# B of a fused Mamba and expert layer in three bf16 parts on 96 partitions, in place of two fp32r parts on 64

### What is the reference?

```python
def _mamba(x, in_proj_w, conv_w, conv_b, x_proj_w, dt_proj_w, dt_proj_b, A_log, D_param, out_proj_w):
    ...
    xc = jax.nn.silu(xc)
    dbl = jnp.einsum('btd,ed->bte', xc, x_proj_w)
    dt = dbl[..., :DT_RANK]
    Bmat = dbl[..., DT_RANK:DT_RANK + D_STATE]
    Cmat = dbl[..., DT_RANK + D_STATE:]
    delta = jax.nn.softplus(jnp.einsum('btr,dr->btd', dt, dt_proj_w) + dt_proj_b)
    A = -jnp.exp(A_log)
    dA = jnp.exp(delta[..., None] * A)
    dBx = delta[..., None] * Bmat[:, :, None, :] * xc[..., None]

    def step(h, inp):
        dA_t, dBx_t, C_t = inp
        h = h * dA_t + dBx_t
        y = jnp.einsum('bdn,bn->bd', h, C_t)
        return (h, y)
    ...
```

### What was edited?

B is split into three bf16 parts of 32 rows each, on 96 partitions, and the broadcasts multiply bf16 by bf16. ScalarE's copy rounds the product to bf16 on 96 partitions; VectorE subtracts and keeps the remainder in fp32 (`resid`) on 96 partitions; at slot 10 ScalarE rounds the remainder twice, to partitions 64 to 95 of a scratch tile (`midp`) and to partitions 32 to 63 of `bc`; at slot 11 VectorE subtracts `midp` from the remainder and writes the third part. The PSUM bank of the product is free after the first subtraction, as before. `midp` shares its space with `crow`, from which C is stored. The fp32r selecting matrix and its copy go, and ScalarE's wait for the previous broadcasts (`B_mm`) goes.

```diff
@@ -92,7 +91,6 @@
         sel = sb("sel", [BCP, 2 * NS], BF16)
-        selr = sb("selr", [BCR, NS], FP32R)
@@ -106,7 +104,7 @@
-        bc = sb("bc", [BCR, 2 * T], FP32R)
+        bc = sb("bc", [BCP, 2 * T], BF16)
@@ -117,7 +115,10 @@
-        crow = sb("crow", [2 * NS, T])
+        resid = sb("resid", [BCP, T])
+        mid32 = sb("mid32", [BCP, T])
+        crow = mid32[0:2 * NS, :]
+        midp = mid32[:, :].bitcast(BF16)[:, 0:T]
@@ -311,7 +312,7 @@
             turns = [("t3", (1,), EXPERT, 1, x3T_done, 1, 1), ("out", (2,), MIDDLE, 1, x1_done, 1, 1),
                      ("delta", (3,), FRONT, 0, delta_read, 1, 1), ("router", (4,), EXPERT, 1, rlog_done, 1, 1),
                      ("z", (5,), FRONT, 0, zs_done, 1, 1), ("t2", (6,), MIDDLE, 1, x2T_done, 1, 1),
-                     ("bc", (7,), FRONT, 0, bc_done, 1, 1), ("h0", (7,), MIDDLE, 1, hid_done, HF, 1),
+                     ("bc", (7,), FRONT, 0, resid_done, 1, 1), ("h0", (7,), MIDDLE, 1, hid_done, HF, 1),
                      ("h1", (8,), MIDDLE, 1, hid_done, HF, 2), ("h2", (9,), MIDDLE, 1, hid_done, HF, 3),
                      ("h3", (10,), MIDDLE, 0, hid_done, HF, 4), ("ffn", FFN_AT, MIDDLE, 1, res_done, 1, 1),
                      ("t1", (12,), NORMS, 0, xnfull_done, 1, 1), ("conv", CONV_AT, NORMS, 0, xc_done, 1, 1)]
@@ -387,7 +388,7 @@
                         last = nc.tensor.matmul(wide(pg, b), zw[w][:, :], xnT[a][:, KC - 1:KC - 1 + length(b)], start=(k == 0), stop=(k == 2))
                     last.then_inc(z_mm, 1)
                 elif name == "bc":
-                    nc.tensor.matmul(pg[0:BCR, 0:length(b)], xbcw[:, 0:BCR], of(xc, b), start=True, stop=True).then_inc(bc_mm, 1)
+                    nc.tensor.matmul(pg[0:BCP, 0:length(b)], xbcw[:, :], of(xc, b), start=True, stop=True).then_inc(bc_mm, 1)
                 elif name == "delta":
                     pe.wait_ge(xc_done, b + 1)
                     nc.tensor.matmul(wide(pg, b), deltaw[:, :], of(xc, b), start=True, stop=True).then_inc(delta_mm, 1)
@@ -408,13 +409,11 @@
                     nc.tensor.matmul(wide(pg, b), f1w[:, k * P:(k + 1) * P], wide(x2T, b), start=True, stop=True).then_inc(hid_mm, 1)
 
             def broadcast(row, bank, b, done):
-                nc.tensor.matmul(wide(bank, b), selr[:, row:row + 1].broadcast_to([BCR, P]), of(bc, b), start=True, stop=True).then_inc(done, 1)
+                nc.tensor.matmul(wide(bank, b), sel[:, row:row + 1].broadcast_to([BCP, P]), of(bc, b), start=True, stop=True).then_inc(done, 1)
 
             def broadcast_B(b, n):
                 if n == 0:
-                    pe.wait_ge(bc_done, b + 1)
-                    if b == 0:
-                        pe.wait_ge(selr_done, 1)
+                    pe.wait_ge(bc_done, 2 * b + 2)
                 if b * NS + n >= R_B:
                     pe.wait_ge(scan_done, b * NS + n - R_B + 1)
                 broadcast(n, B_bank(b, n), b, B_mm)
@@ -576,9 +574,7 @@
                         if front >= 1:
                             act.wait_ge(crow_stored, 16 * front)
                         nc.scalar.activation(wide(crow, front), pG[BANK["bc"]][0:2 * NS, 0:length(front)], ACT.Copy).then_inc(crow_done, 1)
-                        if front >= 2:
-                            act.wait_ge(B_mm, (front - 1) * NS)
-                        nc.scalar.activation(of(bc, front), pG[BANK["bc"]][0:BCR, 0:length(front)], ACT.Copy).then_inc(bchi_done, 1)
+                        nc.scalar.activation(of(bc, front), pG[BANK["bc"]][0:BCP, 0:length(front)], ACT.Copy).then_inc(bchi_done, 1)
                     if front is not None and n == 3:
 
 
@@ -627,6 +623,10 @@
                             act.wait_ge(m1w_split, 2)
                         nc.scalar.activation(hid[:, k, 0:length(middle)], wide(pG[BANK[f"h{k}"]], middle), ACT.Relu,
                                              bias=vec[:, V_FB + k:V_FB + k + 1]).then_inc(hid_done, 1)
+                    if front is not None and n == 10:
+                        act.wait_ge(resid_done, front + 1)
+                        nc.scalar.activation(wide(midp, front)[64:96, :], wide(resid, front)[64:96, :], ACT.Copy).then_inc(midp_done, 1)
+                        nc.scalar.activation(of(bc, front)[32:64, :], wide(resid, front)[32:64, :], ACT.Copy).then_inc(bc_done, 1)
                     for m in DECAYS_AFTER.get(n, ()):
                         b, m = state_at(st, m)
                         if b is not None:
@@ -786,9 +786,8 @@
                     if n == 8 and front is not None:
                         dve.wait_ge(crow_done, front + 1)
                         dve.wait_ge(bchi_done, front + 1)
-                        low = of(bc, front)[2 * NS:BCR, :]
-                        nc.vector.tensor_tensor(low, pG[BANK["bc"]][2 * NS:BCR, 0:length(front)], low.bitcast(FP32),
-                                                ALU.subtract).then_inc(bc_done, 1)
+                        nc.vector.tensor_tensor(wide(resid, front), pG[BANK["bc"]][0:BCP, 0:length(front)], of(bc, front),
+                                                ALU.subtract).then_inc(resid_done, 1)
                     for b, e in experts_at(WEIGH_AT, n, st):
                         if e not in ACT_WEIGHS:
                             weigh(b, e)
@@ -811,6 +810,10 @@
                     if n == 4:
                         if expert is not None:
                             router_head(expert)
+                    if n == 11 and front is not None:
+                        dve.wait_ge(midp_done, front + 1)
+                        nc.vector.tensor_tensor(of(bc, front)[64:96, :], wide(resid, front)[64:96, :], wide(midp, front)[64:96, :],
+                                                ALU.subtract).then_inc(bc_done, 1)
                     if n == slot_in(st, 9, 5) and front is not None:
                         dve.wait_ge(onepd_done, front + 1)
                         dve.wait_ge(lnd_done, front + 1)
```

More of the change, by code:

```diff
@@ L22 @@
 BCP = 96
-BCR = 64
 V_CONVB, V_DTB, V_D, V_G1, V_B1, V_G2, V_B2, V_FB, V_ALOG = 0, 1, 2, 3, 4, 5, 6, 7, 11
@@ L174, in mamba_moe @@
         z_mm, zs_done, bc_mm, bchi_done = sem("z_mm"), sem("zs_done"), sem("bc_mm"), sem("bchi_done")
-        selr_done, bc_done = sem("selr_done"), sem("bc_done")
+        resid_done, midp_done, bc_done = sem("resid_done"), sem("midp_done"), sem("bc_done")
         delta_mm, delta_read, expd_done, lnd_done = sem("delta_mm"), sem("delta_read"), sem("expd_done"), sem("lnd_done")
@@ L477, in _ @@
             nc.scalar.activation(expA[:, :], vec[:, V_ALOG:V_ALOG + NS], ACT.Exp).then_inc(expA_done, 1)
-            nc.scalar.activation(selr[:, :], sel[0:BCR, 0:NS], ACT.Copy).then_inc(selr_done, 1)
             act.wait_ge(deltaw_mm, 1)
```

### What did one profiled run look like?

One profiled execution on the slowest core, in us unless ns is written; L12 is line 12 of the kernel. 1 busy time (PEld: TensorE's weight loads), 2 busy tenths in 40 slices (PEclk: granted clock), 3 DMA queues, 4 the chain that ended last, 5 costly groups with the idle time before them and its releaser, 6 DMA issues.

```text
span 563.8 us, 7889 instructions
## 1 busy us (share of the span) xinstructions
PE 480.2 (85%) x2465; PEld 347.0 (62%) x2465; DVE 415.4 (74%) x736; ACT 401.0 (71%) x771; POOL 405.4 (72%) x445
## 2 busy tenths in 40 slices
PE   1737465798689999999999999979999998998986
PEld 0423133235446876587667776867687777787876
DVE  2068968886976789878988898889979668845330
ACT  4397671857299678977797879676966957865663
POOL 3264893777476869796889788978788786675433
PEclk9958557568678999999999999998999999999999
DMA  7460275055305450355134623561344045232000
GB/s 221 183 267 34 49 178 223 0 149 153 149 1 139 96 216 3 77 141 202 51 73 136 194 69 68 141 203 60 76 113 131 3 85 119 60 45 32 20 10 10
DMA packets 20410, 58.89 MB, mean 104 GB/s; under 512 B 2032, under 2 KB 13344, under 8 KB 14736
## 3 DMA queue, kind: packets, MB, share of 16 engines
q1 hardware_dynamic: 16240, 41.60, 21.1%
q0 software_dynamic: 4128, 16.78, 15.4%
HBM read 39.24 MB, written 2.36 MB: 74 GB/s over the span
## 4 chain that ended last, share of the span: by engine, by line
POOL 48%; issue 18%; PE 17%; ACT 7%; DVE 5%; DMA 3%; SPq 1%; POOLq 0%; ACTq 0%; DVEq 0%
POOL hC L891 22%; POOL xs L879 9%; PE pO L441 5%; POOL rstd L869 4%; PE pH L431 4%; DMA hC<-hC 3%; PE pG L379 3%; POOL hC L899 2%; POOL delta L932 2%; DVE hs L778 1%; PE pG L408 1%; ACT xn L508 1%; PE pBC L411 1%; POOL reld L928 1%; POOL xs L914 1%
## 5 line engine op out<-in xcount | busy, mean ns | idle before, releaser
L891 POOL TENSOR_TENSOR hC<-hs,hC 128x512 f32<-128x512 f32 (+1 forms) x144 | 176.3, 1244 | 56.7 <-DVE hs L778 56.6
L778 DVE TENSOR_TENSOR_SCAN hs<-dA,pBC 128x512 f32<-128x512 f32 (+1 forms) x128 | 145.9, 1140 | 0.1
L441 PEld LDWEIGHTS pO<-m2w,hm 128*128 128x128 f32 x1024 | 123.1, 193 | 13.8 <-issue 12.0
L441 PE MATMUL pO<-m2w,hm 128*128 128x128 f32 x1024 | 128.8, 278 | 1.4 <-ACT ym L521 1.2
L431 PE MATMUL pH<-x3T,m1wp 128*128 128x512 f32 (+1 forms) x432 | 115.0, 403 | 8.8 <-ACT hm L619 8.7
L879 POOL TENSOR_TENSOR xs<-xs,ym 128x512 f32<-128x512 f32 (+1 forms) x72 | 87.2, 1211 | 42.8 <-ACT ym L521 34.1
L673 DVE TENSOR_TENSOR pBC<-u,pBC 128x512 f32<-128x512 f32 (+1 forms) x144 | 90.0, 625 | 34.4 <-PE pBC L411 34.3
L411 PE MATMUL pBC<-bc,selr 64*128 64x512 f32 (+1 forms) x144 | 74.6, 521 | 32.4 <-DVE hs L778 32.4
L431 PEld LDWEIGHTS pH<-x3T,m1wp 128*128 128x128 f32 x432 | 75.4, 194 | 28.6 <-ACT hm L619 10.8
L501 ACT ACTIVATE dA<-delta,negA 128x512 f32<-128x512 f32 (+1 forms) x144 | 84.8, 663 | 0.1
L619 ACT ACTIVATE hm<-pH 128x512 f32<-128x512 f32 (+1 forms) x144 | 72.5, 550 | 15.1 <-PE pH L431 14.0
(11 more groups left out here) (99 smaller groups left out, 645.2 us busy)
## 6 DMA issues: line engine op xcount, KB each, us to landing
hC<-crows SPq DMA_DIRECT2D x28, 1024.0 KB, 4.6
hC<-hC POOLq DMA_DIRECT2D x14, 1024.0 KB, 6.9
hC<-crows SPq DMA_DIRECT2D x8, 512.0 KB, 3.8
hC<-hC POOLq DMA_DIRECT2D x4, 512.0 KB, 5.5
out<-xs SPq DMA_DIRECT2D x7, 256.0 KB, 5.6
hid<-in_moe_w SPq DMA_DIRECT2D x1, 1024.0 KB, 6.1
m2w<-in_moe_w SPq DMA_DIRECT2D x1, 1024.0 KB, 8.1
ym<-in_conv_rows SPq DMA_DIRECT2D x1, 512.0 KB
```

The costliest lines, as they stand in the source:

```text
L441: last = nc.tensor.matmul(tok(pO, j), hm[:, (e % 2) * FE + f, j * P:(j + 1) * P], m2w[:, e, f, :], start=(f == 0), stop=(f == FE - 1))
L778: nc.vector.tensor_tensor_scan(hs[:, n % R_H, 0:length(scan)], dA[:, n, 0:length(scan)], wide(B_bank(scan, n), scan), carry[:, n:n + 1] if ...
L891: nc.gpsimd.tensor_tensor(hC[:, n, 0:length(scan)], hs[:, n % R_H, 0:length(scan)], hC[:, n, 0:length(scan)], ALU.mult).then_inc(hC_done, 1)
```

### What were the times without the change?

| | |
|---|---|
| device time, median of 3 runs | 564.18 us (561.46 to 566.77) |
| the profiled execution, its time / its span | 565.61 us / 563.8 us |
| TensorE matmul (PE) busy | 480.2 us, 85% |
| VectorE (DVE) busy | 415.4 us, 74% |
| ScalarE (ACT) busy | 401.0 us, 71% |
| GpSimd (POOL) busy | 405.4 us, 72% |
| mean granted TensorE clock | 0.908 |
| chain that ended last, by engine | POOL 48%, issue 18%, PE 17%, ACT 7%, DVE 5%, DMA 3% |

### What happened to the run time?

Change in run time: -1.6%.

The changed kernel takes 556.01 us (median of 4 runs, 555.53 to 556.59) against 565.47 us (561.46 to 566.78) for the kernel before on the same chip: ratio 0.9842, 95% interval 0.9805 to 0.988. That is 9.5 us less.

What follows compares the result with a forecast made beforehand. It took TensorE to be nearest its limit in steady rounds, VectorE next, meeting at VectorE's waits for broadcasts. From 564 us, 12 off for half the broadcasts' gain and 5 on for VectorE's subtraction gave 557 us, between 546 and 572.

Steps and rivals of the forecast that it cites:

- The saving per broadcast: Sixteen broadcasts of B a round: 0.42 us on TensorE becomes 0.26 us in bf16, 23 us less over nine units.
- The steady rounds gain 2.6 us each: Steady rounds: TensorE, busy 53.77 of 56.00 us, is nearest its limit; first rounds, 38.88 busy of 60, aren't bound by it.
- Half of the gain reaches the end: Whole kernel: 12 of the 23 us count, as VectorE and GpSimd stay within 6 to 9 us of the round.
- The bound that the prediction set: VectorE's waits for broadcasts before the multiplication by u: 34.3 us, the most quicker broadcasts give directly, about 3.5 a round.
- The added subtraction costs 0.68 us: VectorE, one more subtraction a unit: 0.68 us each, 6 us over nine units, nearly all counted, as 5 us.
- The two ScalarE copies: ScalarE, two added copies a unit: 0.57 us each, 10 us over nine units.
- The chain from ScalarE to VectorE: Copies at ScalarE's slot 10, VectorE at 11: no long wait expected; the three parts are wanted only at slot 14.
- The strongest counter-case: Broadcast hardly under 0.42 us, ScalarE-to-VectorE chain stalls 1 us a round beside 0.7: 575 us; slower by over 1% given 0.21.
- the prediction's picture of engines near their limit that take turns: Steady round of 56.00 us: TensorE busy 53.77, VectorE 49.55, GpSimd 47.23, ScalarE 45.09, so only part of a gain arrives.

### Why the prediction had the right time and partly the wrong cause

The prediction said 557 us, from quicker broadcasts (0.16 us each, 23 us in all, half of which reaches the end) less about 5 us for VectorE's added subtraction. The change measured 556.0 us against 565.5 us. The time was right, in part by luck. The saving of TensorE's time was put at half of what it was, and the share of it that reaches the end at nearly twice what it was, and the two cancelled. The place was wrong too: the gain was expected in the steady rounds, and more than half of it came before them.

**The main cause is the height of the broadcast, 96 partitions in place of 64, and bf16 was not needed.** With fp32r kept and only the height raised to 96 (rows of zeros, the same two parts, no added work) the kernel took 552.9 us against 565.0 us. With bf16 and the height left at 64 it took 558.7 us against 566.0 us. With two bf16 parts on 96 it took 552.0 us. So the height alone gives 12 us and bf16 alone 7 us, but the two together only 13 us. Once the height is 96, the type is worth 0.9 us, hardly more than the spread of the runs; at a height of 64 it is worth 7 us, as the shorter weight load (0.09 us for 0.18) then lies in the open, and from a broadcast's start to the next product went from 0.43 to 0.32 us (medians between 150 and 440 us). Two other things that the change did are not the cause: ScalarE's wait for the previous broadcasts was still there in both kernels on 96 rows, and with the product of B on 96 partitions but the broadcasts on 64 in fp32r, with the added work, the kernel took 566.8 us.

**What the height does.** On 64 rows the broadcast's weight load started together with its matmul, at 303.31 us of the trace before, and the next product's load started only at 303.73 with that product: neither lay under other work. On 96 rows the next load started 0.01 us after the broadcast's own in bf16, and in fp32r the broadcast's own load started 0.23 us ahead of its matmul. It is the change of height that costs and not the height of 64 by itself: where two broadcasts on 64 rows stood one behind the other, at 47.91 us of the trace before, both loads were through in 0.29 us, the second of them under the first product; with two bf16 parts on 64 rows the same pair of loads took 0.11 us. The stretch of six products, a broadcast and sixteen products took 3.88 us with fp32r on 64, 3.80 with bf16 on 64, 3.50 with fp32r on 96 and 3.49 with three bf16 parts on 96. The Trainium skill, TensorEngine Tiling (Array Packing), Key Properties, says that "changing tiling mode (not just tile) drains the TensorE", and, under Available Configurations, lists 64 rows as a mode of its own; the traces agree with it, for nearly all broadcasts on 64 rows (132 of 144) stood behind a product of 128 rows, the load of 64 rows behind another of 64 was hidden, and behind a broadcast on 96 rows the load of 128 rows started at once. That the array drains is the page's word; the rows show only that no load overlaps where the height changes from 128 to 64 or back.

**Where the time was gained.** By the start of the fourth unit's scan the changed kernel was 5.4 us ahead (188.9 for 194.3 us), by the third unit's scan alone (58.3 us for 64.1). The five scans behind it took 273.4 us for 275.3, though TensorE was busy 240.4 us in them and not 264.2. With the height alone, in fp32r, the kernel was 9.0 us ahead by then, and the same five scans took 273.4 us too; with two bf16 parts on 96 rows they took 269.2. These are single executions: the kernel that differs from the changed one only by the place of the third subtraction reached the fourth unit 3.4 us earlier and lost 2.7 us of that in the five scans, so a stretch is known to some 3 us. In the third unit's scan TensorE's clock changes between its two levels (granted 0.81 before, 0.85 after, 0.91 with the height alone), and what the clock gave and what the shorter products gave is not told apart there.

**Step by step.**

- *The saving per broadcast, 0.16 us, put down to bf16's smaller load.* This is the step that failed. It compared the broadcast's 0.42 us with a product's 0.26 us and rightly saw a weight load in the open, but took it that the load would stay in the open and only shrink. The 0.26 us was an average over six start-to-starts, of which the last, to the broadcast, was 0.32 us and itself a part of the cost. The shrinking gave 0.10 us. The rest came from the height, which the prediction did not name as a cause, and half of it lay outside the broadcast: 0.19 us from the broadcast's start to the next product, 0.09 us in the group ahead and 0.11 us in the group behind, 0.39 us in all. TensorE's busy time fell by 47.7 us and not by 23.
- *The steady rounds gain 2.6 us each, since TensorE, busy 53.8 of 56 us, is nearest to its limit there, and the first rounds aren't bound by it.* Missed. Five such rounds gained 1.9 us together in the changed kernel, and more than half of the gain came before them. A busy share of 96% did not mean that TensorE set their length. What does set it was not found.
- *Half of the gain reaches the end.* Without the added work TensorE was busy 43.5 us less (436.7 for 480.2) and the kernel was 13 us faster, which is under a third. With it, of the 47.7 us the kernel kept 9.5. VectorE's waits for broadcasts fell by 19 us, from 34.3 to 15.3; VectorE's own busy time rose by 8.3 us; and its wait for the accumulating DMA rose by 6.8 us, from 17.2 to 24.0. The bound that the prediction set, the 34.3 us of waits, held; over nine units it is 3.8 us a unit, not 3.5.
- *The added subtraction costs 0.68 us, and nearly all of it reaches the end.* It took 1.37 to 1.39 us in five of nine units, as a GpSimd product that had begun 0.43 us ahead of it was still running, and VectorE was busy 8.3 us more, not 6. The two ScalarE copies took 0.63 us each, not 0.57. With the added work beside fp32r broadcasts on 64 rows the kernel took 566.8 us, 0.8 us over the kernel before; beside broadcasts on 96 rows the added work is the difference from 552.0 to 556.0 us, 4 us, measured in two sets of runs, between kernels that differ by ScalarE's wait too. So its price depends on the broadcasts beside it: not to be told from nothing with fp32r on 64 rows, about 4 us on 96 rows. The reading that VectorE is hidden behind TensorE in the first case fits, but no run shows it alone. The forecast of 5 us was near for the changed kernel.
- *The chain from ScalarE to VectorE is late enough not to stall.* Right: VectorE waited 2.3 us in all for the rounded remainder, in two of nine units.
- *The strongest counter-case, 575 us, with a broadcast hardly shorter than 0.42 us.* It didn't happen: 0.22 us in the steady rounds.

**TensorE's time has a falling price.** Busy time against kernel time, without the added work: 480.2 us and 566, 463.6 and 558.7, 438.8 and 552.9, 436.7 and 552.0. With it: 476.4 and 566.8, 457.9 and 559.5 (each broadcast issued twice), 432.5 and 556.0. The first 17 to 19 us off TensorE gave 7.2 us both times, 0.4 us for each; the next 25 to 27 us gave 3.5 us with the added work and 6.8 us without it. The mean granted clock of these kernels went from 0.897 to 0.923 and they ran on more than one chip, so the prices are rough. This fits the prediction's picture of engines near their limit that take turns, but doesn't show it.

**What stays open.** No kernel had three bf16 parts on 64 rows, and none had broadcasts on 128. The added work on 96 rows was not measured on one chip beside the same kernel without it. What sets the length of the middle rounds, and how much of the gain in the third unit's scan is the clock's, was not tested.

### What carries over to other kernels?

Look at the height of small matmuls that stand between full ones: if the weight loads of such a matmul and of the one behind it start with their products and not ahead of them, padding it with zero rows from 64 to 96 can be worth more than a smaller type; here it was 12 us of 565 for 32 rows of zeros, with the same two parts of B. A high busy share is not yet a limit: 24 us less of TensorE's time in five rounds that it had filled to 96% made them 1.9 us shorter. When a change alters two properties at once, price each of them from the trace before: the load behind the broadcast already stood in the open there. And price added work by what else bounds the kernel after the change, not before it.

### What did the runs show of the hardware?

- An fp32r matmul with 64 rows between matmuls of 128 cost 0.38 us more than the same with 96 rows (3.88 for 3.50 us over the same stretch), of which 0.20 us fell on the groups ahead of it and behind it. In bf16 it was 0.31 us (3.80 for 3.49). In ten other places of each kernel, from the experts' product ahead to the second convolution product behind, it was 0.39 us (0.97 for 0.58) and 0.30 us (0.86 for 0.56), by medians.
- Behind a matmul of 64 rows the load for another of 64 rows was hidden (two loads in 0.29 us under products of 0.72 us), and the load for one of 128 rows began only with its own product, 0.42 us after the broadcast's.
- A bf16 weight load of 96 rows took 0.10 us and an fp32r one 0.19 us, while products of 512 columns took 0.21 to 0.22 us from start to start in bf16 (two broadcasts in a row) at the full clock.
- A VectorE subtraction of 32x512 with both inputs in SBUF took 1.38 us where a GpSimd product of 1.26 us that reads SBUF had begun 0.43 us ahead of it, 0.79 us where such a product had begun 1.02 us ahead, and 0.68 us where it was over 0.07 us after the subtraction's start. In the first two cases the subtraction ended 0.54 us after GpSimd's product. The Trainium skill, SBUF — State Buffer, Who interferes with whom, says that VectorE's `tensor_tensor` with both inputs in SBUF contends with GpSimd's reads; the three times agree. Moving the subtraction saved 4.3 us of VectorE's busy time and nothing that showed in the kernel's.
